# A weight load laid out in two partition halves, and a block-diagonal fill by plain copies

## The chip, the cores and the metric

The kernel runs on one core of a Trainium2 chip. The metric is the device time of one execution in microseconds; of several executions the median is given. The engines are named TensorE (PE in the rows, PEld its weight loads), VectorE (DVE), ScalarE (ACT), GpSimd (POOL) and SyncE (SP). SP and ACT issue DMAs from queues of their own (SPq, ACTq in the rows).

## What is computed

The reference has two layers. Of the first, this case needs only the beginning: a conditioned linear map whose weights are decoded for each of 128 sequences from a condition vector `mu` of 64 numbers.

```python
# mu (128, 64), W_dec (64, 129 * 30), b_dec (129 * 30), V (30, 128), x (128, 32, 128)
U = (mu @ W_dec + b_dec).reshape(B, IN_DIM + 1, K)      # IN_DIM = 128, K = 30
param = jnp.einsum('bik,kj->bij', U, V)
weight, bias = param[:, :-1, :], param[:, -1, :]
out = jnp.einsum('bsd,bde->bse', x, weight) + bias[:, None, :]
# then: x = x + mixture of 8 experts(out), top 2;  x = x + conditioned four-layer FFN(x)
```

The mixture of experts, the second layer's normalizations and embeddings and its FFN follow; the change doesn't touch them.

## The kernel before

The 4,096 tokens stand transposed, in 8 blocks (`b`) of 512. A setup stage comes first: it computes `U`, the folded expert weights `A96`, the gates of the blocks and the split weights of the FFN. Then, for each block, TensorE computes the expert layers (steps `H` and `O`), the normalizations' transposes and the FFN (`F`). The order of all this on each engine is written by hand in the strings of `ORDER`, and semaphores tie the engines together. The setup of `U`, which is ahead of `ORDER`, is written out in each engine's function.

**How `U` is made.** For each of the 30 values of k, `U[:, i, k]` is the product of `mu` with the 64 x 128 matrix `W_dec[:, i, k]`. The weights `W_dec` are 64 rows (m) of 3,840 numbers (128 values of i, 30 of k, k fastest), and 30 more for the bias column. To read them with all 128 partitions, the kernel splits each row into two halves (h) of 1,920: partition 2m + h of the tile `Wd` holds half h of row m. So one DMA (L421, `Wd<-W_dec_in`, 960 KB) fills 128 partitions. `muT` holds `mu` transposed, each row twice (partitions 2m and 2m + 1).

A product for one k has the 128 partitions as its rows of contraction and needs a 128 x 128 matrix `Wp[:, k, :]` that has, on the partitions of h = 0, the first 64 columns filled and zeros in the last 64, and on those of h = 1 the other way round. Since the two kinds of partitions alternate, the kernel builds it with a mask: `half[0]` is 1 on even partitions and 0 on odd ones, `half[1]` the reverse (loaded by a tiny DMA from an identity matrix). For each group of four k, `PIECES` names the engine that does it, "v" for DVE (L1395, L1396) and "a" for ACT (L1085, L1086); it multiplies all 128 partitions of `wd` by `half[0]` into the first 64 columns and by `half[1]` into the last 64. That is ten DVE and six ACT instructions. `wd_u`, the bias part, is loaded twice per row by ACT's queue and scaled by `half[0]` on DVE (L1398).

TensorE first runs four warm-up products (L815, on a tile filled by DVE), waits, and then runs the 30 products (L830), a transpose of `V` (L829) and two small products (L824, L826) between them. DVE and ACT add the bias column and store `U` as `Uall` (L1407, L1092). Then TensorE applies `U` to the tokens (step `tm`, L557), computes `A96` from `W1T` (step `A`, L811), and so on into the experts' layers (L642, L650).

**The queues at the start.** SP's queue issues the mask, `muT`, `Wd`, the first block of tokens, `W1T`, and then some 16 smaller and larger loads. ACT's queue issues `wd_u`, `bdec`, `V`, `keepP`, `earlyP`, then a bias column `bdec_u`. DVE and ACT wait for the semaphore `ld_wd` (48, for the three loads of SP) before their first copy. POOL has nothing to do in this part; its first step, `tcl0`, follows `U`.

Of the kernel before, what the change touches and what calls it, by code (L numbers as in the profile page):

```python
# [7 lines left out]
ALU = mybir.AluOpType  # L8
ACT = mybir.ActivationFunctionType
# [6 lines left out]
P = 128  # L16
# [21 lines left out]
def build(nc, A, out):  # L38
# [23 lines left out]
    with ExitStack() as ctx:  # L62
# [14 lines left out]
        def sems(*names):  # L77
# [46 lines left out]
        bdec = gap[:, KA:KA + KR]  # L124
        wd_u = gap[:, KA + KR:KA + 2 * KR]
        bdec_u = gap[0:KR, KA + 2 * KR:KA + 2 * KR + 1]
        half = [gap[:, KA + 2 * KR + 1 + h:KA + 2 * KR + 2 + h] for h in range(2)]
        earlyP = sb("earlyP", [P, 10 * P + 3 * NI + E + 3], stack=early)
# [38 lines left out]

        wd = Wd[:, :].rearrange("m (i k) -> m k i", k=KR)
        turned_wd = [Wp[:, :, h * DH:(h + 1) * DH] for h in range(2)]
        warmA = sb("warmA", [2, P], stack=early)  # L170
# [53 lines left out]

        ld_v, ld_wd, ld_wu, ld_bd, ld_small, ld_W1T, ld_const, ld_state = sems("ld_v", "ld_wd", "ld_wu", "ld_bd", "ld_small", "ld_W1T", "ld_const", "ld_state")
        ld_x = sems("ld_x0", "ld_x1")
# [3 lines left out]
            "ct_in", "dchain", "warm_ready", "setup0", "vt_mm", "vt_ready", "u_mm", "u_even", "u_odd", "g8_ready")  # L230
        wd_dve, wd_act, wu_ready = sems("wd_dve", "wd_act", "wu_ready")
        a_mm, a_hi, a_lo, ix_ready, pchain = sems("a_mm", "a_hi", "a_lo", "ix_ready", "pchain")
# [182 lines left out]
        def _(sp):  # L415
            def load(dst, src, s):
                sp.dma_start(dst, src).then_inc(s, 16)  # L417

            load(gap[:, KA + 2 * KR + 1:KA + 2 * KR + 3], A["keepP"][0:2, 0:2].unsqueeze(0).broadcast_to([MU, 2, 2]), ld_wd)
            load(muT[:, :], A["cond_512T"].unsqueeze(1).broadcast_to([MU, 2, B]), ld_wd)  # L420
            load(Wd[:, :], A["W_dec"][:, 0:KR * D].rearrange("m (h c) -> m h c", h=2), ld_wd)  # L421
            load(keep[0][:, :], A["xT"][:, 0:T], x_in[0])
# [118 lines left out]
        def _(pe):  # L541
# [275 lines left out]
            for k in range(KR):  # L817
                if k % 4 == 0:
                    who = PIECES[k // 4]
                    pe.wait_ge(wd_dve if who == "v" else wd_act, PIECES[:k // 4 + 1].count(who))  # L820
                if k == 28:
                    pe.wait_ge(vt_ready, 1)
                    pe.wait_ge(wu_ready, 1)
                    pe.matmul(bank[7][0:KR, 256:256 + B], wd_u, muT[:, :], start=True, stop=True)  # L824
                    pe.wait_ge(ld_small, 16)
                    pe.matmul(bank[7][0:KA, 384:384 + E], VT3, wgf, start=True, stop=True)  # L826
                if k == 20:
                    pe.wait_ge(ld_v, 32)
                    pe.transpose(bank[7][:, 384:384 + KR], Vk[:, :], ident[0:KR, 0:KR]).then_inc(vt_mm, 1)  # L829
                mm = pe.matmul(bank[k // 4][:, (k % 4) * B:(k % 4 + 1) * B], Wp[:, k, :], muT[:, :], start=True, stop=True)  # L830
                if k % 4 == 3 or k == KR - 1:
                    mm.then_inc(u_mm, 1)
# [12 lines left out]
        def _(act):  # L845
# [226 lines left out]

            load(wd_u, A["W_dec"][:, KR * D:KR * (D + 1)].unsqueeze(1).broadcast_to([MU, 2, KR]), ld_wu)
            load(bdec, A["b_dec"][:, 0:KR * D].rearrange("o (i k) -> (o i) k", k=KR), ld_bd)
# [5 lines left out]
            load(bdec_u, A["b_dec"][:, KR * D:KR * (D + 1)].rearrange("o k -> k o"), ld_bd)  # L1080
            act.wait_ge(ld_wd, 48)
            for q in range(8):
                if PIECES[q] == "a":
                    mine = slice(4 * q, min(4 * q + 4, KR))
                    act.activation(turned_wd[0][:, mine, :], wd[:, mine, :], ACT.Copy, scale=half[0])  # L1085
                    act.activation(turned_wd[1][:, mine, :], wd[:, mine, :], ACT.Copy, scale=half[1]).then_inc(wd_act, 1)  # L1086
            load(w12s[:, :], A["w12T"], ld_w[0])
# [11 lines left out]
        def _(dve):  # L1099
# [265 lines left out]
            def tcl(b):  # L1365

                dve.wait_ge(tc_hi, b + 1)
                if b >= 3:
                    dve.wait_ge(ts_stored[b % 2], 16 * ((b - 1) // 2))
                dve.wait_ge(tc_lo, b)  # L1370
# [19 lines left out]
            dve.tensor_copy(onesR[:, :], onesf[:, :])  # L1390
            dve.wait_ge(ld_wd, 48)
            for q in range(8):
                if PIECES[q] == "v":
                    mine = slice(4 * q, min(4 * q + 4, KR))
                    dve.tensor_scalar(turned_wd[0][:, mine, :], wd[:, mine, :], half[0], None, ALU.mult)  # L1395
                    dve.tensor_scalar(turned_wd[1][:, mine, :], wd[:, mine, :], half[1], None, ALU.mult).then_inc(wd_dve, 1)  # L1396
            dve.wait_ge(ld_wu, 16)
            dve.tensor_scalar(wd_u, wd_u, half[0], None, ALU.mult).then_inc(wu_ready, 1)  # L1398
            for q in range(0, 8, 2):
# [22 lines left out]
        def _(pool):  # L1422
# [53 lines left out]
            steps = {"tab": tables, "tcl": lambda i, b: tcl(b), "ix": lambda i: ixs(), "rt": root, "srt": lambda i: s_root()}  # L1476

            run(steps, ORDER["POOL"])

# [66 lines left out]
```

## Time and profile before

| | us |
|---|---|
| median of 3 runs | 432.53 (431.96 to 432.87) |
| the profiled execution | 432.53 |
| its span | 430.6 |
| TensorE busy | 412.8 (96%) |
| DVE busy | 313.0 (73%) |
| ACT busy | 291.9 (68%) |
| POOL busy | 115.1 (27%) |

The span runs from the first instruction to the last; 1.9 us of the execution lie around it. Busy shares are means over the whole span. The slices of the page divide the span into 40 parts of 10.8 us each; a digit is the busy share in tenths.

### The profile page before, as it was taken

To read this page: it belongs to the slowest core of one execution; us is meant where nothing else is said; L and a number is where in the kernel's file an instruction comes from. 1 tells how busy PE (TensorE), PEld (TensorE's weight loads), DVE (VectorE), ACT (ScalarE), POOL (GpSimd) and SP (SyncE) were. 2 spreads that over 40 slices of the span, in tenths; PEclk is the share of its full clock that TensorE was granted. 3 is DMA by queue.
4 is the path that set the end of the run, shared out by engine and by line. 5 is a ranking of instruction groups with operands and counts; after the bars stand their busy time and mean duration, and the time that the engine had idled before them with its cause. 6 is when DMAs were issued, how large, how long until landed. Compare 5 with 4: busy or idle time off the path is not lost.

```text
span 430.6 us, 5742 instructions
## 1 busy us (share of the span) xinstructions
PE 412.8 (96%) x1804; PEld 270.1 (63%) x1804; DVE 313.0 (73%) x656; ACT 291.9 (68%) x518; POOL 115.1 (27%) x122
## 2 busy tenths in 40 slices
PE   6988999999999999999999999999999999898995
PEld 3755555545566765776567655776577657677774
DVE  4897899988995587658866757677963798656643
ACT  3687867877756864677646784786578475757653
POOL 0048102443525610244153000457035031110000
PEclk9996899999999999999999999999999999999999
DMA  6986547553443341334530260336402210000000
GB/s 232 356 355 210 140 102 193 138 171 105 128 124 107 107 129 50 105 73 107 141 99 32 57 164 0 89 69 175 153 0 65 73 56 0 2 0 24 2 24 27
DMA packets 30216, 45.07 MB, mean 105 GB/s; under 512 B 3717, under 2 KB 22634, under 8 KB 29674
## 3 DMA queue, kind: packets, MB, share of 16 engines
q1 hardware_dynamic: 25792, 32.88, 26.6%
q0 software_dynamic: 3584, 10.49, 7.5%
q10 hardware_dynamic: 810, 1.33, 0.9%
q8 instruction: 15, 0.25, 0.2%
q14 instruction: 15, 0.12, 0.1%
HBM read 40.68 MB, written 4.03 MB: 104 GB/s over the span
## 4 chain that ended last, share of the span: by engine, by line
PE 77%; DVE 9%; DMA 6%; issue 3%; ACT 3%; SPq 1%; POOL 1%; DVEq 0%; ACTq 0%; POOLq 0%
PE bank L752 21%; PE bank L650 20%; PE bank L788 7%; PE bank L698 7%; PE bank L642 5%; PE bank L737 5%; DMA gwbs<-gate_w 3%; PE bank L666 2%; PE bank L705 2%; DMA t_split<-tsS 2%; PE bank L830 2%; PE bank L777 1%; DMA Wd<-W_dec_in 1%; SPq L417 1%; PE bank L711 1%
## 5 line engine op out<-in xcount | busy, mean ns | idle before, releaser
L650 PE MATMUL bank<-mG,W 128*128 128x512 f32 x256 | 121.4, 600 | 0.2 <-DVE mG L1186 0.2
L897 ACT ACTIVATE mG<-bank,keepP 128x512 f32<-128x512 f32 x128 | 85.2, 687 | 29.3 <-PE bank L642 19.1
L1460 POOL TENSOR_TENSOR rstd<-ve,mhalf 128x4 f32<-128x4 f32 x24 | 32.7, 1364 | 206.3 <-DVE ve L1201 206.2
L1186 DVE TENSOR_TENSOR mG<-mG,gwbs 128x1024 f32<-128x1024 f32 x64 | 77.3, 1218 | 3.0 <-DMA gwbs<-gate_w 2.5
L650 PEld LDWEIGHTS bank<-mG,W 128*128 128x128 f32 x256 | 48.0, 192 | 40.0 <-issue 35.6
L642 PE MATMUL bank<-ts,A 96*128 96x512 f32 x128 | 64.5, 546 | 1.4 <-DVE A L1308 0.7
L962 ACT ACTIVATE G<-bank,keepP 128x512 f32<-128x512 f32 x48 | 32.1, 691 | 27.9 <-PE bank L752 27.8
L1441 POOL DMA_INDIRECT gp<-pgb_in,ixall x32 | 35.7, 1114 | 26.6 <-issue 9.2
L752 PE MATMUL bank<-hB_h,h2w_h 128*128 128x512 f32 x96 | 39.8, 414 | 0.0
L752 PE MATMUL bank<-hA_h,h1w_h 128*128 128x512 f32 x96 | 38.7, 403 | 0.0
L1444 POOL DMA_INDIRECT gcm<-ctm,ixcm x32 | 35.4, 1108 | 9.7 <-issue 9.4
L752 PE MATMUL bank<-hB_l,h2w_h 128*128 128x512 f32 x96 | 37.7, 393 | 0.0
L752 PE MATMUL bank<-hA_l,h1w_h 128*128 128x512 f32 x96 | 37.6, 392 | 0.0
L642 PEld LDWEIGHTS bank<-ts,A 96*128 96x128 f32 x128 | 24.4, 196 | 20.0 <-issue 12.1
L1271 DVE TENSOR_TENSOR hC_l<-G,hC_h 128x1024 fp32r<-128x1024 f32 x12 | 14.7, 1224 | 29.0 <-ACT hC_h L987 26.0
L954 ACT ACTIVATE G<-bank,hs 128x512 f32<-128x512 f32 x24 | 16.5, 687 | 12.8 <-PE bank L737 12.7
L1258 DVE SCALAR_TENSOR_TENSOR G<-G,bank 128x512 f32<-128x512 f32 x24 | 16.4, 684 | 9.0 <-ACT G L954 8.4
L752 PEld LDWEIGHTS bank<-hA_h,h1w_h 128*128 128x128 f32 x96 | 18.0, 188 | 5.1 <-issue 1.0
L752 PEld LDWEIGHTS bank<-hB_h,h2w_h 128*128 128x128 f32 x96 | 18.1, 188 | 5.0 <-issue 1.4
L752 PEld LDWEIGHTS bank<-hB_l,h2w_h 128*128 128x128 f32 x96 | 18.1, 188 | 4.7 <-issue 1.0
L1271 DVE TENSOR_TENSOR hB_l<-G,hB_h 128x1024 fp32r<-128x1024 f32 x12 | 14.5, 1221 | 8.8 <-ACT hB_h L987 8.6
L737 PE MATMUL bank<-fin_h,w_h 128*128 128x512 f32 x48 | 20.8, 432 | 0.0
(241 smaller groups left out, 775.8 us busy)
## 6 DMA issues: line engine op xcount, KB each, us to landing
gwbs<-gate_w SPq DMA_DIRECT2D x32, 512.0 KB
keep<-xT_in SPq DMA_DIRECT2D x8, 256.0 KB, 6.1
outT<-keep SPq DMA_DIRECT2D x8, 256.0 KB, 2.0
t_split<-tsS SPq DMA_DIRECT2D x7, 192.0 KB
ts<-t_split SPq DMA_DIRECT2D x7, 192.0 KB
W1T<-W1T_in SPq DMA_DIRECT2D x1, 1024.0 KB, 10.5
W<-W2T_in SPq DMA_DIRECT2D x1, 1024.0 KB, 13.3
hs<-h1T_in SPq DMA_DIRECT2D x1, 1024.0 KB, 11.6
```

Source lines behind the costliest of these rows:

```text
L642: pe.matmul(HM[n % 2][:, :], A96[:, c * P:(c + 1) * P], ts[b % 2][:, :], start=True, stop=True).then_inc(h_mm, 1)
L650: mm = pe.matmul(OACC[:, :], W2[:, e * HC + c, :], mG[n % NMG][:, c, :], start=False, stop=(e == E - 1 and c == HC - 1))
L698: mm = pe.matmul(XL[:, :], wmix[:, m, :], src[:, :], start=False, stop=(m == 3))
L737: mm = pe.matmul(FB[use % 3][:, :], w12[a][:, w_, k * P:(k + 1) * P], fin[x_][:, :], start=(n == 0), stop=(n == end))
L752: mm = pe.matmul(FB[use % 3][:, :], w[a][:, kc, c * P:(c + 1) * P], src[x_][:, kc, :], start=(kc == 0 and n == 0), stop=(kc == FC - 1 and ...
L788: mm = pe.matmul(tail_bank(j, FC + k), w[a][:, kc, c * P:(c + 1) * P], src[x_][:, kc, j.cols], start=(kc == 0 and n == 0), stop=(kc == FC ...
L897: act.activation(mG[e % NMG][:, c % HC, :], HM[n % 2][:, :], ACT.Gelu, bias=b1c[:, c:c + 1]).then_inc(m_gelu, 1)
L962: act.activation(G[:, k % FC, :], FB[(b * USES + FC + k) % 3][:, :], ACT.Gelu, scale=fsc[:, k + FC:k + FC + 1])\
L1186: dve.tensor_tensor(mine, mine, gate.unsqueeze(1).broadcast_to([P, HC, TT, P]), ALU.mult).then_inc(m_q, 1)
L1441: pool.indirect_dma_start(out=gp[b % 2][:, t, :], out_offset=None, in_=A["pgb"], in_offset=bass.IndirectOffsetOnAxis(ap=ixall[:, 0, j:j + ...
L1444: pool.indirect_dma_start(out=gcm[b % 2][:, t, :], out_offset=None, in_=CT, in_offset=bass.IndirectOffsetOnAxis(ap=ixcm[:, j:j + 1].bitcas ...
L1460: step(pool.tensor_tensor(rstd[:, n, :], ve[:, n, :], mhalf[:, :], ALU.pow))
```

## The change

The tile `Wd` gets its two halves in two blocks of partitions: row m of half 0 on partition m, of half 1 on partition 64 + m. The source of the DMA is read in the order (h, m, c) for it; it is still one DMA into 128 partitions. `muT` is loaded by two DMAs, one for each block of 64 partitions, now by ACT's queue. With the halves in blocks the mask is not needed: each copy takes 64 partitions of one half to their 64 columns, without a scale. The other two blocks of `Wp` are zeros that POOL writes once, with two fills of 64 partitions x 1,920 elements; the copies wait for them (`wp_zero`). `wd_u` is loaded on 64 partitions, not scaled, and its product has 64 rows of contraction. The load of the mask goes, and so does the semaphore `ld_wu`. One guard around a wait in the DVE step `tcl` goes too; it was always true for the blocks for which DVE runs the step.

```diff
-        wd = Wd[:, :].rearrange("m (i k) -> m k i", k=KR)
-        turned_wd = [Wp[:, :, h * DH:(h + 1) * DH] for h in range(2)]
+        halves = (slice(0, MU), slice(0, DH)), (slice(MU, P), slice(DH, D))
+        wd = [Wd[rows, :].rearrange("m (i k) -> m k i", k=KR) for rows, _ in halves]
+        turned_wd = [Wp[rows, :, cols] for rows, cols in halves]
...
-            load(gap[:, KA + 2 * KR + 1:KA + 2 * KR + 3], A["keepP"][0:2, 0:2].unsqueeze(0).broadcast_to([MU, 2, 2]), ld_wd)
-            load(muT[:, :], A["cond_512T"].unsqueeze(1).broadcast_to([MU, 2, B]), ld_wd)
-            load(Wd[:, :], A["W_dec"][:, 0:KR * D].rearrange("m (h c) -> m h c", h=2), ld_wd)
+            load(Wd[:, :], A["W_dec"][:, 0:KR * D].rearrange("m (h c) -> h m c", h=2), ld_wd)
             load(keep[0][:, :], A["xT"][:, 0:T], x_in[0])
...
-                    pe.wait_ge(wu_ready, 1)
-                    pe.matmul(bank[7][0:KR, 256:256 + B], wd_u, muT[:, :], start=True, stop=True)
+                    pe.matmul(bank[7][0:KR, 256:256 + B], wd_u, muT[0:MU, :], start=True, stop=True)
...
-            load(wd_u, A["W_dec"][:, KR * D:KR * (D + 1)].unsqueeze(1).broadcast_to([MU, 2, KR]), ld_wu)
+            for at in (0, MU):
+                load(muT[at:at + MU, :], A["cond_512T"], ld_wd)
+            load(wd_u, A["W_dec"][:, KR * D:KR * (D + 1)], ld_wd)
...
-            act.wait_ge(ld_wd, 48)
+            act.wait_ge(ld_wd, 64)
+            act.wait_ge(wp_zero, 2)
...
-                    act.activation(turned_wd[0][:, mine, :], wd[:, mine, :], ACT.Copy, scale=half[0])
-                    act.activation(turned_wd[1][:, mine, :], wd[:, mine, :], ACT.Copy, scale=half[1]).then_inc(wd_act, 1)
+                    act.activation(turned_wd[0][:, mine, :], wd[0][:, mine, :], ACT.Copy)
+                    act.activation(turned_wd[1][:, mine, :], wd[1][:, mine, :], ACT.Copy).then_inc(wd_act, 1)
...
-            dve.wait_ge(ld_wd, 48)
+            dve.wait_ge(ld_wd, 64)
+            dve.wait_ge(wp_zero, 2)
...
-                    dve.tensor_scalar(turned_wd[0][:, mine, :], wd[:, mine, :], half[0], None, ALU.mult)
-                    dve.tensor_scalar(turned_wd[1][:, mine, :], wd[:, mine, :], half[1], None, ALU.mult).then_inc(wd_dve, 1)
-            dve.wait_ge(ld_wu, 16)
-            dve.tensor_scalar(wd_u, wd_u, half[0], None, ALU.mult).then_inc(wu_ready, 1)
+                    dve.tensor_copy(turned_wd[0][:, mine, :], wd[0][:, mine, :])
+                    dve.tensor_copy(turned_wd[1][:, mine, :], wd[1][:, mine, :]).then_inc(wd_dve, 1)
...
+            pool.memset(Wp[0:MU, :, DH:D], 0.0).then_inc(wp_zero, 1)
+            pool.memset(Wp[MU:P, :, 0:DH], 0.0).then_inc(wp_zero, 1)
+            pool.wait_ge(wp_zero, 2)
             run(steps, ORDER["POOL"])
```

What stands on SP at the program's start, as a difference (`gap` is the tile that holds the mask and some small vectors, `keep` a block of tokens):

```order
-L417 DMA gap<-keepP_in 128x1x2
-L417 DMA muT<-cond_512T_in 128x1x128
 L417 DMA Wd<-W_dec_in 128x1x1920
 L417 DMA keep<-xT_in 128x512
```

The load of `Wd` is now the first DMA of SP's queue; the row gives the destination's sizes, which have not changed.

On ACT, before (`hs` is the tile in which `Wp` lies):

```order
L1071 DMA gap<-W_dec_in 128x1x30
L1071 DMA gap<-b_dec_in 128x30
L1071 DMA Vk<-V_in 30x128
L1071 DMA keepP<-keepP_in 128x166
L1071 DMA earlyP<-earlyP_in 128x1315
L1079 ACT_TABLE_LOAD
L1079 ACTIVATE warmA<-onesf 2x64
L1071 DMA gap<-b_dec_in 30x1
L1085 ACTIVATE hs<-Wd,gap 128x4x64
L1086 ACTIVATE hs<-Wd,gap 128x4x64
```

On ACT, in the changed kernel:

```order
L1068 DMA muT<-cond_512T_in 64x128 x2
L1068 DMA gap<-W_dec_in 64x30
L1068 DMA gap<-b_dec_in 128x30
L1068 DMA Vk<-V_in 30x128
L1068 DMA keepP<-keepP_in 128x166
L1068 DMA earlyP<-earlyP_in 128x1315
L1078 ACT_TABLE_LOAD
L1078 ACTIVATE warmA<-onesf 2x64
L1068 DMA gap<-b_dec_in 30x1
L1085 ACTIVATE hs<-Wd 64x4x64
L1086 ACTIVATE hs<-Wd 64x4x64
```

Two loads of `muT` stand ahead of the others, and the copies read `Wd` alone, on 64 partitions.

## Rows read from the trace of the kernel before

**Rows 1.** The page: span, busy times, TensorE's busy tenths in 40 slices.
```profile
span 430.6 us, 5742 instructions
...
PE 412.8 (96%) x1804; PEld 270.1 (63%) x1804; DVE 313.0 (73%) x656; ACT 291.9 (68%) x518; POOL 115.1 (27%) x122
...
PE   6988999999999999999999999999999999898995
```

**Rows 2.** Chain of waits, 0 to 60 us: start us, us, what.
```profile
0.73 0.70 SPq L417
...
2.34 5.69 DMA Wd<-W_dec_in
...
8.05 0.46 DVE hs L1395
8.52 0.38 DVE hs L1396
...
13.91 1.98 PE bank L830 x16
```

**Rows 3.** Windows: length, busy PE, PEld, DVE, ACT, POOL, clock, DMA share, GB/s.
```profile
20.00:24.00 4.00, 4.00 (x49) 3.21 (x49) 3.70 (x12) 2.98 (x8) 2.26 (x4) 1.00 1.02 424
...
6.00:9.00 3.00, 0.32 (x2) 0.00 (x1) 0.94 (x3) 0.95 (x2) 0.00 (x0) 1.00 0.97 352
...
34.00:36.00 2.00, 1.10 (x5) 0.60 (x4) 1.80 (x5) 1.07 (x3) 1.65 (x3) 0.86 0.41 129
36.00:45.00 9.00, 8.45 (x15) 4.07 (x15) 6.54 (x9) 7.38 (x11) 7.48 (x6) 0.50 0.78 260
...
105.60:105.70 0.10, 0.10 (x1) 0.00 (x0) 0.10 (x1) 0.10 (x1) 0.00 (x0) 1.00 0.51 123
...
156.00:156.10 0.10, 0.10 (x1) 0.00 (x0) 0.10 (x1) 0.10 (x1) 0.00 (x0) 1.00 1.16 451
```

**Rows 4.** DMA view, 154.8 to 157 us: the store of `outT`.
```profile
DMA packets 145, 0.27 MB, mean 123 GB/s; under 512 B 16, under 2 KB 16, under 8 KB 144
```

**Rows 5.** DMA view, 105.2 to 106.3 us: three loads of `OG`.
```profile
DMA packets 120, 0.05 MB, mean 45 GB/s; under 512 B 24, under 2 KB 120, under 8 KB 120
```

**Rows 6.** Timeline: start us, us, engine, line, operation, tiles (idle before, releaser).
```profile
3.63 0.43 SPq L417 DMA_DIRECT2D W1T<-W1T_in  x1
...
3.80 0.40 ACTq L1071 DMA_DIRECT2D gap<-b_dec_in  x1
...
19.00 0.24 PEld L811 LDWEIGHTS bank<-W1T,gap 128*96 128x96 f32 x2
```

**Rows 7.** DMA issues: KB each, us from issue to landing.
```profile
W1T<-W1T_in SPq DMA_DIRECT2D x1, 1024.0 KB, 10.5
...
gap<-b_dec_in ACTq DMA_DIRECT2D x1, 0.1 KB, 8.6
```

**Rows 8.** Timeline, TensorE: warm-up, first product of `U`, L650 at two clock levels.
```profile
3.31 0.34 PEld L815 LDWEIGHTS bank<-Uall 128*128 128x128 f32 x1 [0.52 <-issue]
...
5.30 0.19 PEld L815 LDWEIGHTS bank<-Uall 128*128 128x128 f32 x1 [0.24 <-issue]
...
9.03 4.70 PE L830 MATMUL bank<-muT,hs 128*128 128x128 f32 x40 [2.71 <-DVE hs L1396]
...
41.41 3.62 PE L650 MATMUL bank<-mG,W 128*128 128x512 f32 x4
...
46.13 1.88 PE L650 MATMUL bank<-mG,W 128*128 128x512 f32 x4
```

**Rows 9.** Timeline, DVE, ACT and POOL: fills, copies and POOL's first operation.
```profile
0.90 0.48 DVE L1382 MEMSET Uall<- 128x512 f32 x1 [0.90 <-PEq L1534]
...
8.73 0.77 ACT L1086 ACTIVATE hs<-Wd,gap 128x256 f32<-128x256 f32 x1
...
11.78 0.24 DVE L1398 TENSOR_SCALAR gap<-gap 128x30 f32<-128x30 f32 x1
...
21.49 1.25 POOL L1454 TENSOR_TENSOR ts<-tT,ts 32x512 fp32r<-32x512 f32 x1 [21.06 <-ACT ts L857]
```

More of the change, by code:

```diff
@@ L124, in build @@
         bdec = gap[:, KA:KA + KR]
-        wd_u = gap[:, KA + KR:KA + 2 * KR]
+        wd_u = gap[0:MU, KA + KR:KA + 2 * KR]
         bdec_u = gap[0:KR, KA + 2 * KR:KA + 2 * KR + 1]
-        half = [gap[:, KA + 2 * KR + 1 + h:KA + 2 * KR + 2 + h] for h in range(2)]
         earlyP = sb("earlyP", [P, 10 * P + 3 * NI + E + 3], stack=early)
@@ L222, in build @@
         CT = nc.dram_tensor("ctm", [A["ctg"].shape[0] * A["msg"].shape[0], 3 * P], F32, kind="Internal").ap()
-        ld_v, ld_wd, ld_wu, ld_bd, ld_small, ld_W1T, ld_const, ld_state = sems("ld_v", "ld_wd", "ld_wu", "ld_bd", "ld_small", "ld_W1T", "ld_const", "ld_state")
+        ld_v, ld_wd, ld_bd, ld_small, ld_W1T, ld_const, ld_state = sems("ld_v", "ld_wd", "ld_bd", "ld_small", "ld_W1T", "ld_const", "ld_state")
         ld_x = sems("ld_x0", "ld_x1")
@@ L230, in build @@
             "ct_in", "dchain", "warm_ready", "setup0", "vt_mm", "vt_ready", "u_mm", "u_even", "u_odd", "g8_ready")
-        wd_dve, wd_act, wu_ready = sems("wd_dve", "wd_act", "wu_ready")
+        wd_dve, wd_act, wp_zero = sems("wd_dve", "wd_act", "wp_zero")
         a_mm, a_hi, a_lo, ix_ready, pchain = sems("a_mm", "a_hi", "a_lo", "ix_ready", "pchain")
@@ L1367, in tcl @@
                 dve.wait_ge(tc_hi, b + 1)
-                if b >= 3:
-                    dve.wait_ge(ts_stored[b % 2], 16 * ((b - 1) // 2))
+                dve.wait_ge(ts_stored[b % 2], 16 * ((b - 1) // 2))
                 dve.wait_ge(tc_lo, b)
```

## The prediction

> **What bounds the kernel now.** Read the page first [rows 1]. The span is 430.6 us and TensorE is busy for 96% of it; only the first slices and two near the end are below nine tenths. So whatever delays TensorE at the start comes out at the end almost one for one. The change touches nothing but the first 18 us, so the second view is the chain of waits over that stretch [rows 2]. It begins at 0.73 us with two small loads that SP issues, then comes the load of `Wd` (issued at 2.34, landed 5.69 us later, at 8.03), then two DVE copies (0.46 and 0.38), and from 9.03 on TensorE's products for `U` (L830), one behind the other, of which the later part still takes 1.98 us from 13.91. TensorE has nothing else to do before that load: its first product, at 9.03, has 2.71 us of idle time ahead of it, so the warm-up ended at 6.3 [rows 8]. Of that time of `Wd` the reader should note that it is not only latency: 960 KB have to be moved.
>
> The third view is the DMA. In the stretch 20 to 24 us the 16 DMA engines are full (share 1.02) and move 424 GB/s [rows 3], which is 26.5 GB/s for each of them.
>
> **The load of `Wd`, the term that decides.** Before, the source is read in the order (m, h, c), with outermost size 64, into 128 partitions. After, it is (h, m, c), with outermost size 2, into the same 128 partitions. The order of SP shows one row for it in either kernel, but what it reads first has changed. How many engines a transfer uses can be read from the trace. Every transfer ends with some packets of a few bytes, which the page counts under 512 B. The store of `outT`, 128 partitions of 2 KB, stands almost alone at 154.8 to 157: 145 packets, 16 of them small [rows 4]. Three loads of `OG`, outermost size 8, stand at 105.2 to 106.3: 120 packets, of which 96 are data (32 for each load) and 24 small, 8 for each load [rows 5]. The shares in short windows say the same: 0.51 while `OG` is loaded, 1.16 for `outT` (over 1 since the packets' times overlap) [rows 3]. I read this as one small packet for each engine in use, and the number of engines as bounded by the outermost size: 16 and 8. With an outermost size of 2 the 960 KB would go through 2 of the 16 engines.
>
> The Trainium skill, "DMA: Bandwidth & Descriptors", section "Why a DMA increments its semaphore by 16 and not by 1", has it as a rule: the number of engines is the largest up to 16 that divides the slowest dimension of both sides, which is 2 here. By that rule the sum is the forecast; by the 128 partitions of the destination alone it would be that of the first rival. The trace agrees, with its 16 and 8.
>
> The price. Each of the two engines moves 491.5 KB in place of 61.4 KB, so 430.1 KB more; at 26.5 GB/s that is 16.2 us. SP's queue loses the two small loads ahead of `Wd`, so it is issued at 0.73 in place of 2.34, 1.6 us earlier [rows 2]. The rest of the 5.69 us (start, and the packets of ACT's queue on the same engines) stays. Landing: 0.73 + 5.69 + 16.2 = 22.6 us, against 8.03, so **+14.6 us**. From below: two engines that run as in the best short window (451/16 = 28.2 GB/s) [rows 3] make it 15.3 - 1.6 = 13.7. From above: 352 GB/s, as over 6 to 9 us, is 22 GB/s each [rows 3], and makes it 19.5 - 1.6 = 17.9. I take the 26.5, from the longest full stretch.
>
> **Who is late behind it.** SP's other loads queue on all 16 engines, so their shares on these two stand behind `Wd` and land up to 14.6 us later too. `W1T` (issued 3.63, 10.5 to landing, so 14.1) would be there at 28.7; its first use is at 19.00 [rows 6, 7], and that moves to about 36. It stays covered, with 7 us of slack in place of 5; the loads behind it have later uses. Were that cover gone, nothing beyond the 14.6 could come of it, since everything shifts by the same backlog.
>
> **TensorE's clock.** TensorE would idle from 6.3 to 23.6 us. The granted clock was 0.50 (1.2 GHz) over 36 to 45 us, behind a stretch in which TensorE was busy 1.10 of 2 us, and it was 1.00 (2.4 GHz) over 6 to 9 us, the idle time behind the warm-up included [rows 3]. At the kernel's start, after no work at all, the weight loads of the warm-up have gaps of 0.52 us at 3.31 and 0.24 at 5.30 [rows 8], which looks like the lower level for the first 3 us of work. At the lower level four matmul records of L650 take 3.62 us, at the upper 1.88 [rows 8]. An idle time of 17 us resembles the kernel's start, so I expect the `U` products (8 us of TensorE in all) to begin at the lower level. With 3 us there the loss is 1.5, with 8 us it is 4 or more (work that takes 8 at full speed would take up to 15.5 if none of it ran fast); I take 5 us at the lower level, **+2.5 us**, nearer the start's row than the dip's.
>
> The Trainium skill, "TensorE: Matmul & The Clock Gate", section "What's actually happening", says that the throttled state is the default and that activity releases it. With it the term is 2.5, without it 0. The rows of the start and of 36 to 45 us agree; the 2.7 us of idle time that cost nothing neither speak for nor against it.
>
> **The other edits.** ACT's queue issues three loads where it issued one (`muT` twice, then `wd_u`); SP took 0.70 us to issue such a small load [rows 2], so the two more cost some 1.4 us of issuing. The slowest small load of this queue, the bias column `bdec_u`, was issued at 3.80 and took 8.6 us [rows 6, 7]; with the 1.4 it lands by 14, and all that ACT issues ahead of it no later: 0 under a wait to 22.6. ScalarE's table load and its warm-up copy move back as much, and nobody waits for them before `Wd`. The ten DVE copies and six ACT copies stay in number and in elements per partition (256), with 64 partitions in place of 128 and no scale. Only the first two DVE copies lie on the path: 0.46 and 0.38. For a plain copy on 64 partitions the nearest rows are DVE's 0.24 us for 30 elements and ACT's 0.77 for 256 [rows 9]; so two of them are between 0.4 us less and 0.7 more on the path, and I take the 0.46 of the same length: 0. The DVE scaling of `wd_u` (0.24 us) lay at 11.78 beside TensorE's work: 0 [rows 9]. The two POOL fills are 1,920 elements each. The DVE fill of 512 elements took 0.48 (so 1.8 for 1,920), the POOL operation on 512 elements 1.25 (so 4.7) [rows 9]; both together end between 4.1 and 9.9 us, 12 us or more ahead of `Wd`: 0. POOL's own first work was at 21.49 and is not held up.
>
> **Further down** everything is the same work. One thing could give some back: by 36 us plus the shift, the initial loads no longer compete with `gate_w` and `t_split`, and the 0.50 stretch need not come back at the same place, since it depends on how the small TensorE work of 30 to 36 us falls. I take 0 for it, and give it a rival.
>
> **The sum.** The profiled execution took 432.53 us (430.6 of span and 1.9 around it), which is the median of the three runs. 432.5 + 14.6 + 2.5 = 449.6, say **449.5 us**.
>
> **The rivals.**
> First, faster: the load spreads over 16 engines after all, because the destination still has 128 partitions. Then `Wd` lands 1.6 us earlier, at 6.4, and if the POOL fills end near their lower bound (4.1) all of it arrives at the end: 430.9 us. Against it stand the small packets [rows 4, 5]. Chance 0.04.
> Second, POOL as the bound: 16 engines, and fills that end at 9.9, 1.9 us behind the old landing: 434.4 us. It decides from fills of more than 3.7 us each. Chance 0.03.
> Third, two engines and a long lower level: the whole of the `U` phase and the small products behind it at 1.2 GHz, as 36 to 45 us were, some 14 us of TensorE time at half speed: 447.1 + 7 = 454 us. For it: the 0.50 before lasted over the whole 36 to 45 us although TensorE was busy 8.45 of them [rows 3]. Chance 0.15.
> Fourth, two engines and the dip of 36 to 45 gone. By the windows it lasted at least 9.6 us (9 at 0.50, and 0.56 of the 2 at 0.86), so about 4.8 to gain; ACT was busy 7.38 of those 9 us [rows 3], which would leave 1.6 if ACT then set the pace. I put it at 4, nearer the first: 445.5 us. Chance 0.18.
>
> **How the numbers follow.** The forecast has 0.60, the rivals 0.04, 0.03, 0.15 and 0.18. The predicted time is the forecast's. The range covers forecast, third and fourth rival with the bounds of the transfer (-0.9 and +3.3): 443.0 to 456.0; outside are the first two rivals, and the case in which the transfer's upper bound and the long lower level meet, or its lower bound and a dip that gives all of its 4.8 us back. A measurement of this kernel can tell about 0.2%, 0.9 us, from no change. Faster: the first rival, 0.04. Within 0.2%: 0.01, a mixture of the first two. Slower: 0.95.
>
> **What would show it.** Right: the landing of `Wd` at some 22 us from issue, a DMA share near 2/16 = 0.13, with some 53 GB/s, in the last microseconds before it lands (the other 14 engines go on with the loads queued behind it and run dry), TensorE's first L830 near 23.6, and a granted clock of 0.50 there. Wrong: `Wd` landed within 6 us of its issue (then the first two rivals), or DVE's first copy released by POOL (then the second). The forecast fails if the two engines are not two, or if something later than 40 us makes up for the lost time, which nothing in the page suggests with TensorE at nine tenths throughout.

## The result, and the profile after

| | before | after |
|---|---|---|
| median, us | 432.33 | 455.48 (453.87 to 456.99) |
| ratio, with its 95% interval | 1 | 1.0534 (1.0492 to 1.0575) |
| the profiled execution, us | 432.53 | 456.51 |
| its span, us | 430.6 | 454.7 |
| landing that releases the first copy, us | 8.03 | 29.95 |
| first product of `U` on TensorE, us | 9.03 | 30.91 |
| first L642 (L640 after), us | 35.27 | 59.46 |

The 432.33 is the median of four executions of the kernel before, the three behind the 432.53 among them. The change makes the kernel 5.3% slower, 23.2 us by the medians and 24.1 us by the two spans. The forecast was 449.5, in a range of 443.0 to 456.0.

The page of the kernel after, against [rows 1]: span, busy TensorE, its busy tenths and its clock in slices of 11.4 us, and the packets of the whole execution.

```profile
span 454.7 us, 5746 instructions
...
PE 414.7 (91%) x1804; PEld 272.5 (60%) x1804; DVE 314.6 (69%) x655; ACT 292.0 (64%) x518; POOL 118.5 (26%) x124
...
PE   4029889999999999999999999999999999899996
...
PEclk9559969999999999999999999999999999999998
...
DMA packets 30010, 45.06 MB, mean 99 GB/s; under 512 B 3511, under 2 KB 22428, under 8 KB 29468
```

TensorE's busy time grew by 1.9 us only (412.8 to 414.7), and its share fell from 96% to 91%: the lost time is idle time, and it stands in the second and third slice. The clock fell in the same slices.

The chain of waits, 0 to 60 us (start, us, what), against [rows 2]:

```profile
1.96 27.98 DMA gap<-W_dec_in
29.97 0.39 DVE hs L1395
30.37 0.41 DVE hs L1396
...
30.91 6.94 PE bank L827 x40
...
38.03 1.98 PE bank L827 x16
...
59.46 0.80 PE bank L640
```

Where `Wd` stood with 5.69 us there is now a wait of 27.98. The view names `wd_u` (`gap<-W_dec_in`), the last issued of the four loads that share the semaphore `ld_wd`; which of the four came last it can't tell. The experiment with one token (below), where `wd_u` has a semaphore of its own, names `Wd` itself at 30.10. TensorE's first 40 products take 6.94 us in place of 4.70 [rows 8]; the next 16 take 1.98 as before.

The windows (length, busy PE, PEld, DVE, ACT, POOL, clock, DMA share, GB/s), against [rows 3]:

```profile
14.00:18.00 4.00, 0.00 (x0) 0.00 (x0) 0.00 (x0) 0.00 (x0) 0.00 (x0) 0.50 0.14 53
30.00:36.00 6.00, 5.08 (x25) 5.12 (x26) 4.95 (x11) 4.83 (x10) 0.00 (x0) 0.53 1.01 373
60.00:70.00 10.00, 9.45 (x20) 4.69 (x19) 6.72 (x10) 8.10 (x12) 8.01 (x6) 0.51 0.80 257
```

From 14 to 18 us no engine computes, and 2 of the 16 DMA engines (a share of 0.14, 53 GB/s) work. The clock is at its lower level when the products start. The last row is the dip to half speed that stood at 36 to 45 us before; it has moved with the work, and it was not saved.

The timeline of SP's and ACT's queues (start, us, queue, line, what), against [rows 6]:

```profile
0.72 0.75 SPq L417 DMA_DIRECT2D Wd<-W_dec_in  x1
0.74 1.20 ACTq L1068 DMA_DIRECT2D muT<-cond_512T_in  x2
...
1.96 0.62 ACTq L1068 DMA_DIRECT2D gap<-W_dec_in  x1
2.13 0.56 SPq L417 DMA_DIRECT2D W1T<-W1T_in  x1
...
2.76 3.97 SPq L417 DMA_DIRECT2D G<-keepB_in  x3
...
8.43 4.11 SPq L417 DMA_DIRECT2D iota<-iota_in  x2
```

`Wd` is issued first, at 0.72. Then SP's own issuing slows down: three small loads of `G` took it 3.97 us, two of `iota` 4.11.

The DMA view up to 32 us (KB each, us from issue to landing), against [rows 7]:

```profile
W1T<-W1T_in SPq DMA_DIRECT2D x1, 1024.0 KB, 30.6
...
gap<-b_dec_in ACTq DMA_DIRECT2D x1, 0.1 KB, 20.4
```

`W1T` lands at 2.13 + 30.6 = 32.7; its first use is at 43.12, so it stays covered. So the whole time is accounted for: 21.9 us at the landing (29.95 against 8.03), 2.2 in the first 40 products (6.94 against 4.70), and from there nothing is lost or regained: the first L640, at 59.46, is 24.2 us later than the first L642 of the kernel before, and the end is 24.1 later. In the timeline of the kernel before, that product is

```profile
35.27 1.11 PE L642 MATMUL bank<-ts,A 96*128 96x512 f32 x2 [0.75 <-DVE A L1308]
```

### The profile page after: what moved, and what is told of

Its sections match the earlier page's. It is cut to its first block, busy times and chain, and to the rows that moved or that the text cites. A ratio compares the mean times of both kernels' runs of the same rounds, so it can differ in the third digit from the quotient of the medians.

```text
span 454.7 us, 5746 instructions
## 1 busy us (share of the span) xinstructions
PE 414.7 (91%) x1804; PEld 272.5 (60%) x1804; DVE 314.6 (69%) x655; ACT 292.0 (64%) x518; POOL 118.5 (26%) x124
## 2 busy tenths in 40 slices
DMA packets 30010, 45.06 MB, mean 99 GB/s; under 512 B 3511, under 2 KB 22428, under 8 KB 29468
## 3 DMA queue, kind: packets, MB, share of 16 engines
q0 software_dynamic: 3584, 10.49, 7.2%
## 4 chain that ended last, share of the span: by engine, by line
PE 78%; DVE 8%; DMA 7%; ACT 3%; issue 2%; POOL 1%; ACTq 0%; DVEq 0%
PE bank L648 21%; PE bank L750 20%; PE bank L786 6%; PE bank L696 6%; PE bank L640 6%; DMA gap<-W_dec_in 6%; PE bank L735 5%; PE bank L664 2%; PE bank L827 2%; PE bank L703 2%; PE bank L775 1%; DMA gwbs<-gate_w 1%; ACT mG L894 1%; PE bank L628 1%; PE bank L709 1%
## 5 line engine op out<-in xcount | busy, mean ns | idle before, releaser
L1458 POOL TENSOR_TENSOR rstd<-ve,mhalf 128x4 f32<-128x4 f32 x24 | 32.7, 1363 | 206.1 <-DVE ve L1201 206.0
L640 PE MATMUL bank<-ts,A 96*128 96x512 f32 x128 | 64.5, 547 | 1.8 <-DVE A L1308 1.0
L640 PEld LDWEIGHTS bank<-ts,A 96*128 96x128 f32 x128 | 24.5, 197 | 20.3 <-issue 11.1
L827 PE MATMUL bank<-muT,hs 128*128 128x128 f32 x60 | 9.7, 332 | 24.5 <-DVE hs L1396 24.5
L827 PEld LDWEIGHTS bank<-muT,hs 128*128 128x128 f32 x60 | 9.2, 244 | 24.9 <-issue 24.9
## 6 DMA issues: line engine op xcount, KB each, us to landing
W1T<-W1T_in SPq DMA_DIRECT2D x1, 1024.0 KB, 30.6
```

The costliest lines, as they stand in the source:

```text
L640: pe.matmul(HM[n % 2][:, :], A96[:, c * P:(c + 1) * P], ts[b % 2][:, :], start=True, stop=True).then_inc(h_mm, 1)
L1458: step(pool.tensor_tensor(rstd[:, n, :], ve[:, n, :], mhalf[:, :], ALU.pow))
```

## The experiments

Three questions were open: whether the order of the source alone does it, why two engines cost 21.9 us and not 14.6, and whether the rest of the change is free or a gain once the load is wide again.

**1. The one token alone.** The kernel before, with nothing changed but the order of the source. Its output is wrong, since `U` is made from misplaced rows; only its time is used.

```diff
-load(Wd[:, :], A["W_dec"][:, 0:KR * D].rearrange("m (h c) -> m h c", h=2), ld_wd)
+load(Wd[:, :], A["W_dec"][:, 0:KR * D].rearrange("m (h c) -> h m c", h=2), ld_wd)
```

> The kernel before with one token changed: the source of Wd is read as (h, m, c). All else, the masked copies, the loads of muT and of the mask, is as before; so the weights stand on other partitions than the masks and muT assume, and U is computed from misplaced rows. Theory: this alone makes the load use 2 engines, Wd lands near 31 us (1.6 us later than in the changed kernel, since two small loads are ahead of it), time 455 to 458. Rival (the other edits carry a part of the loss): the time is clearly under that of the changed kernel, by what they cost.

Measured: 456.67 us, ratio 1.0535 (1.0488 to 1.0582), the same as the whole change. Its chain of waits:

```profile
2.34 27.76 DMA Wd<-W_dec_in
```

Issued as late as before (2.34) and landed 27.76 us later in place of 5.69. It landed at 30.10, only 0.15 us behind the 29.95 of the changed kernel, where it was issued 1.6 us earlier. The packets tell how. Here are the page's rows of the kernel before, and of this one:

```profile
DMA packets 30216, 45.07 MB, mean 105 GB/s; under 512 B 3717, under 2 KB 22634, under 8 KB 29674
```

```profile
DMA packets 30202, 45.07 MB, mean 99 GB/s; under 512 B 3703, under 2 KB 22620, under 8 KB 29660
```

The bytes are the same, and 14 small packets are gone: by the reading of [rows 4, 5], one for each engine that a load uses, the load of `Wd` went from 16 engines to 2. This is what the Trainium skill, "DMA: Bandwidth & Descriptors", section "Why a DMA increments its semaphore by 16 and not by 1", gives for a slowest dimension of 2; the trace agrees with 3717 - 3703 = 14. One token carries the whole loss.

**2. The load wide again, everything else of the change kept.** Two loads of 64 rows each; the waits on `ld_wd` go from 64 to 80.

```diff
-load(Wd[:, :], A["W_dec"][:, 0:KR * D].rearrange("m (h c) -> h m c", h=2), ld_wd)
+load(Wd[0:MU, :], A["W_dec"][:, 0:KR * DH], ld_wd)
+load(Wd[MU:P, :], A["W_dec"][:, KR * DH:KR * D], ld_wd)
```

> The changed kernel, with the one load of Wd as two loads of 64 rows each (one for each half, into the same partitions as in the changed kernel). Each load's outermost size is 64 on both sides. Theory (the engines in use follow the outermost size): both loads use 16 engines, Wd lands near 7.2 us, the first L830-type product starts near 8.2, no idle time at the lower clock, time 431.0 to 432.0. Rival (the block layout, the strided source or the masks' replacement is what is slow, whatever the number of engines): Wd lands near 30 us again and the time stays near 455.

Measured: 436.15 us, ratio 1.0057 (1.0032 to 1.0082). Of the 5.3% all but 0.6% is back, but it isn't faster than before, as it was expected to be (431.0 to 432.0 us). The chain of waits, and TensorE's timeline (with the idle time ahead and its releaser):

```profile
2.24 7.28 DMA gap<-W_dec_in
```

```profile
10.49 6.33 PE L828 MATMUL bank<-muT,hs 128*128 128x128 f32 x40 [3.97 <-DVE hs L1397]
```

The loads of `Wd` took 5.6 us to land, so the second one, issued near 1.3, was there near 7. But the copies started at 9.54, with the last of the small loads of ACT's queue: `wd_u`, 7.5 KB, took 7.28 us beside a full `Wd`. Before, it was issued 1.6 us ahead of `Wd` and took 2.2. Behind it the clock had fallen, and 40 products took 6.33 us. The condition of the copies has become wider (it now includes `muT` and `wd_u`), and this costs 1.5 us and the clock.

**3. Between 2 and 16 engines.** `Wd` in two loads as above, the rows dealt out in four or eight blocks by `"(m a) c -> a m c"`, so that the outermost size is 4 or 8; `muT` and `wd_u` in the same way. A third kernel, made later, has `"(a m) c -> a m c"` with a=4 for `Wd` alone, on top of the kernel of experiment 5.

```diff
+load(Wd[0:MU, :], A["W_dec"][:, 0:KR * DH].rearrange("(m a) c -> a m c", a=4), ld_wd)
+load(Wd[MU:P, :], A["W_dec"][:, KR * DH:KR * D].rearrange("(m a) c -> a m c", a=4), ld_wd)
```

> The changed kernel with two loads of Wd whose outermost size is 4 (rows m = 4 m' + a in the order a, m'), and muT and wd_u loaded in the same row order. Theory: 4 engines, 245.8 KB each. If an engine moves what it moved in the changed kernel (23.5 us more for 430.1 KB more, 18.3 GB/s), Wd lands at 0.73 + 5.7 + 10.1 = 16.5 us and the time is 432.3 + 8.5 + 2 for the clock = 443. If it moves 26.5 GB/s, as I had put it, it lands at 13.4 and the time is near 439. Rival (the source's order is slow as such): near 455.

> As the run with outermost size 4, with 8. Theory: 8 engines, 122.9 KB each: Wd lands at 0.73 + 5.7 + 3.4 = 9.8 us at 18.3 GB/s for an engine, at 8.7 with 26.5; the time is 434 or 433, if the clock stays up in the wait, which ends 1 to 2 us later than before. Rival: near 455.

> The kernel with muT ahead of Wd on SP, with only the two loads of Wd rewritten so that their outermost dimension is 4 (rows split in four blocks, same bytes and same packets); muT and wd_u stay as they are. It is the point at 4 engines without the small loads on the same few engines. Theory: each of four engines carries a quarter of the 491 KB that one of two carries half of, so Wd takes about 7.5 to 11 us where the 2 engines of the changed kernel took 28; first product near 15 to 19 us, time 439 to 444 us. Rival: the 28.77 us of the earlier run with 4 engines was not due to the small loads, and the rate of an engine with this few neighbours is much lower than priced; then the first product stays past 24 us and the time over 447 us.

| outermost | median, ratio (interval) | packets under 512 B | first product |
|---|---|---|---|
| 2 (after) | 455.48, 1.0534 (1.0492 to 1.0575) | 3511 | 30.91 |
| 4, (m a) | 452.29, 1.0422 (1.0379 to 1.0466) | 3481 | 28.77 |
| 8, (m a) | 440.56, 1.0158 (1.0114 to 1.0202) | 3501 | 16.58 |
| 4, (a m) | 435.23, 1.0066 (1.0036 to 1.0096) | 3541 | 10.04 |
| 64 (experiment 2) | 436.15, 1.0057 (1.0032 to 1.0082) | 3541 | 10.49 |

Fewer engines are slower, among the kernels that really use fewer. Both (m a) kernels missed their expected times (452.29 against 443 or 439, 440.56 against 434 or 433). The rival, a source order that is slow as such (near 455 for both), would fit the 452.29 but not the 440.56. The counts fit one packet for each engine of each load: the kernel after has 2 for `Wd`, 32 for `muT`, 16 for `wd_u`, together 50; five loads of 4 have 20, so 30 fewer, 3481; five of 8 have 40, so 10 fewer, 3501. But the price isn't in proportion. Four engines with 245.8 KB each should be 7.0 us later than sixteen (184.3 KB more at 26.5 GB/s), and the first product was 18.3 later; eight should be 2.3 later and were 6.1. The windows of the kernel with four show why this is not a plain queue:

```profile
10.00:12.00 2.00, 0.00 (x0) 0.00 (x0) 0.00 (x0) 0.00 (x0) 0.00 (x0) 0.80 1.09 178
12.00:14.00 2.00, 0.00 (x0) 0.00 (x0) 0.00 (x0) 0.00 (x0) 0.00 (x0) 0.50 1.14 179
```

All 16 engines have packets under way (1.09, 1.14), yet together move 178 GB/s, where a full stretch moved 424 [rows 3]. So the engines are taken, but not by bytes. Narrow loads and the wide ones behind them may hold each other up, but this isn't shown: experiment 5 has such a stretch with wide loads of `Wd` and `muT` too. And three kinds of load were narrowed at once, so these two points can't be used as a price for each engine.

The third kernel was meant to be the clean point, and it missed its forecast of 439 to 444 by being as fast as 16 engines. Its count says why: 3541, not 3541 - 24. It used all 16 engines. My reading is this: rows in four blocks that follow each other, (a m), are one dimension of 64 again, since the source's rows are equally spaced, while rows dealt out, (m a), can't be merged. By these counts it is not the text of the pattern that decides but what is left of it after merging. A clean point at 4 engines wasn't measured.

**4. Where the 7.3 us more than forecast come from.** In the changed kernel, ACT waits for `ld_wd` to reach 64 before its later loads (first kernel), SP does so behind `Wd` (second), or both do (third).

```diff
+act.wait_ge(ld_wd, 64)
 load(bdec, A["b_dec"][:, 0:KR * D].rearrange("o (i k) -> (o i) k", k=KR), ld_bd)
```

```diff
 load(Wd[:, :], A["W_dec"][:, 0:KR * D].rearrange("m (h c) -> h m c", h=2), ld_wd)
+sp.wait_ge(ld_wd, 64)
 load(keep[0][:, :], A["xT"][:, 0:T], x_in[0])
```

> The changed kernel, with ACT's queue held: behind muT and wd_u it waits for all of ld_wd before it issues bdec, V, keepP, earlyP and bdec_u. Theory A (the 7.3 us by which Wd landed later than I had put it are packets of ACT's queue that take turns with those of Wd on the two engines): Wd's load is done 22 to 24 us after the start in place of 29.95. Theory B (they come from the loads of SP that stand behind Wd, through contention of the other 14 engines): no change, 29 to 30 us. The total time is not the measure here, since bdec and the others now come later: 447 to 452 by A, 456 or more by B.

> The changed kernel, with SP's queue held: behind Wd it waits for all of ld_wd before it issues the first block of tokens, W1T and all others. Theory A (ACT's packets): Wd lands at 28 to 30 us as before. Theory B (SP's other loads): at 22 to 24 us. Both may have a share; the landings of this run and of the one with ACT held tell it. Time 455 or more by A, 448 to 452 by B.

> The changed kernel with both waits at once: SP issues the load of Wd and then waits until ld_wd has reached 64 before its next load, and ACT issues muT twice and wd_u and then waits for the same count before the load of bdec. Beside Wd nothing is left on the DMA engines but muT and wd_u. Theory: the loss of 21.9 us before the first copy is two parts, the two engines' own rate (the 14.6 us of the forecast's term) and the loads that share those two engines (7.3 us). Then the release of the first copy comes at about 22 to 23 us here, as against 29.95 in the changed kernel, 26.17 with ACT held alone and 25.2 with SP held alone. Rival: the two engines' own rate was priced too low, and the other loads cost less than the two single runs say; then the release comes at 24.5 to 25.5. The time says little, since every held load lands late: 447 to 457 us.

| held | first copy released at | median, ratio (interval) |
|---|---|---|
| nothing (after) | 29.95 | 455.48, 1.0534 (1.0492 to 1.0575) |
| ACT | 26.17 | 456.92, 1.0538 (1.0489 to 1.0588) |
| SP | 25.20 | 452.40, 1.0434 (1.0383 to 1.0486) |
| both | 22.19 | 452.79, 1.0453 (1.0386 to 1.0519) |

The chains of waits with ACT held, with SP held and with both held, and the DMA view of the last from 7 to 22 us:

```profile
1.96 24.21 DMA gap<-W_dec_in
```

```profile
1.96 23.24 DMA gap<-W_dec_in
```

```profile
1.96 20.23 DMA gap<-W_dec_in
```

```profile
DMA packets 118, 0.79 MB, mean 52 GB/s; under 512 B 14, under 2 KB 16, under 8 KB 118
```

Alone, two engines move 52 GB/s, 26 each, where the forecast had taken 26.5; and the release comes at 22.19, as the theory had it (22 to 23), not at 24.5 or later. So the own rate of the two engines gives 14.2 us of the loss (22.19 - 8.03), and the other loads, which are all issued after `Wd`, give 7.8 (29.95 - 22.19). ACT's loads cost 3.8 of it and SP's 4.8 when the other's are there; together 8.6, a little more than the 7.8 of both. Neither theory of the first two runs holds alone: 26.17 and 25.20 lie between what the two had for each. The single packets in the trace show how `Wd` loses the time. With both held, 14 of its 128 packets of 7,680 B start in every 2 us from 8 to 20 us, and each takes 0.29 us. In the changed kernel it is 7 to 14 from 4 to 28 us, and those of 4 to 12 us take 0.44 on average. That later packets take turns with `Wd`'s on its two engines fits this, but the records don't name the engine, so a slowing by the traffic of the other 14 isn't ruled out. The times hardly fall, since the held loads then land late themselves: with ACT held, the next wait in the chain is one of 8.20 us for `b_dec`. With SP held, SP issued the three loads of `G` in 0.87 us in place of 3.97, and with the one token of experiment 1 they took 7.42: the slow issuing comes with the narrow transfer.

**5. Is the rest of the change a gain, once the load is wide?** First `muT`'s two loads go ahead of two loads of `Wd` on SP, and `wd_u` gets a semaphore of its own, which TensorE waits for where it needs it.

```diff
-load(Wd[:, :], A["W_dec"][:, 0:KR * D].rearrange("m (h c) -> h m c", h=2), ld_wd)
+for at in (0, MU):
+    load(muT[at:at + MU, :], A["cond_512T"], ld_wd)
+load(Wd[0:MU, :], A["W_dec"][:, 0:KR * DH], ld_wd)
+load(Wd[MU:P, :], A["W_dec"][:, KR * DH:KR * D], ld_wd)
...
-for at in (0, MU):
-    load(muT[at:at + MU, :], A["cond_512T"], ld_wd)
-load(wd_u, A["W_dec"][:, KR * D:KR * (D + 1)], ld_wd)
+load(wd_u, A["W_dec"][:, KR * D:KR * (D + 1)], ld_wu)
```

> The two-loads version (16 engines), with muT's two loads on SP ahead of Wd, as before the change, and wd_u under a semaphore of its own that only TensorE's product for the bias waits for. In the two-loads version DVE's first copy was released by wd_u's load at 9.5 us, not by Wd. Theory (small loads of ACT's queue that are issued beside Wd wait for their turn between its packets): this version waits for Wd again, which lands near 8.3, the first product of U comes at 9.2 at the upper clock level, and the time is 432 to 433, within 0.2% of before. Rival (the copies or the fills cost it): near 435, as the two-loads version.

Measured: 435.28 us, ratio 1.0035 (1.0008 to 1.0063). `Wd` landed at 9.60, 1.6 us later than before and 1.3 later than expected, and the products took 6.33 as in experiment 2. The copies waited for `Wd` again, as the theory had it, but `Wd` itself was slow. The windows from 8 to 9 us, of the kernel before and of this one:

```profile
8.00:9.00 1.00, 0.00 (x0) 0.00 (x1) 0.94 (x3) 0.95 (x2) 0.00 (x0) 1.00 0.96 323
```

```profile
8.00:9.00 1.00, 0.00 (x0) 0.00 (x0) 0.00 (x0) 0.00 (x0) 0.00 (x0) 1.00 1.06 199
```

All 16 engines are under way in both, but here they move 199 GB/s in place of 323. Why is open: the two loads, the order of the source and the POOL fills differ from the kernel before, and no run left out one of them alone. In the timeline of TensorE:

```profile
10.57 6.33 PE L831 MATMUL bank<-muT,hs 128*128 128x128 f32 x40 [4.05 <-DVE hs L1398]
```

The next kernel adds two warm-up products to it; another one only lengthens the warm-up of the changed kernel, to 30 products.

```diff
-WARM = (T, T, T, T // 2)
+WARM = (T, T, T, T, T, T // 2)
```

```diff
-WARM = (T, T, T, T // 2)
+WARM = (T,) * 30
```

> The kernel with muT ahead of Wd on SP, and two more warm-up products of 512 columns on TensorE (0.86 us each at the full clock), so that the idle time before the first product of L831 is about 2.3 us instead of 4.05. Theory (the clock's fall in the idle time cost that version 1.6 us, 6.33 for 40 products as against 4.70): the 40 products take 4.70 us again, the granted clock stays at 1.00 from 10 to 14 us, and the time comes 1.6 us below that version: 433 to 434 us, within 0.2% of before. Rival: the gain is given back elsewhere, as with 30 warm-up products, where the 40 products took 4.70 too and the time didn't fall; then 435 us.

> The changed kernel with 30 warm-up products of 512 columns in place of 3.5, so that TensorE has work until near 29 us. Theory (the idle time let the clock fall, and that cost 2.2 us): the granted clock is 1.00 at 31 us, the first 40 records of the U products take 4.7 us in place of 6.9, and the time falls by 2.2 to near 453. Rival (those products were slow for another reason, such as the DMA traffic beside them): they stay at 6.9 and the time near 455.5.

Measured: 434.54 us, 1.0021 (0.9995 to 1.0048) with two more; 457.92 us, 1.0558 (1.0518 to 1.0597) with 30 in the changed kernel. TensorE's timelines:

```profile
10.25 4.70 PE L831 MATMUL bank<-muT,hs 128*128 128x128 f32 x40 [0.83 <-DVE hs L1398]
```

```profile
30.36 4.70 PE L827 MATMUL bank<-muT,hs 128*128 128x128 f32 x40 [0.65 <-DVE hs L1396]
```

In both the 40 products ran at the upper level, 4.70 us as before: the idle time was the cause of the slow ones. The gain at the end is smaller than the 1.6 or 2.2 us at the start. With two more products the clock fell later in the profiled execution. Four products of L812 that took 1.96 us without them took 3.57:

```profile
24.36 3.57 PE L812 MATMUL bank<-W1T,gap 128*96 128x512 f32 x4
```

But this was the slowest of twelve executions (436.60 us; the others 433.13 to 436.01), so the fall need not stand in the others. By the ratios (1.0035 and 1.0021) the time fell by 0.6 us, within what the intervals allow. With 30, the first L640 came 2.8 us earlier and the span of the profiled execution fell by 1.5 to 453.2, though the spans of all executions overlap (452.7 to 454.1 with 30, 452.0 to 455.1 in the changed kernel). In the profiled one, 4.5 us of the execution lay outside the span in place of 1.8. I have no row for those 2.7 us; whether the warm-up would pay in this kernel stays open.

The last one puts one half of `muT` and of `Wd` on each queue; against the changed kernel, the first lines are SP's and those behind the dots ACT's.

```diff
-load(Wd[:, :], A["W_dec"][:, 0:KR * D].rearrange("m (h c) -> h m c", h=2), ld_wd)
+load(muT[0:MU, :], A["cond_512T"], ld_wd)
+load(Wd[0:MU, :], A["W_dec"][:, 0:KR * DH], ld_wd)
...
-for at in (0, MU):
-    load(muT[at:at + MU, :], A["cond_512T"], ld_wd)
-load(wd_u, A["W_dec"][:, KR * D:KR * (D + 1)], ld_wd)
+load(muT[MU:P, :], A["cond_512T"], ld_wd)
+load(Wd[MU:P, :], A["W_dec"][:, KR * DH:KR * D], ld_wd)
+load(wd_u, A["W_dec"][:, KR * D:KR * (D + 1)], ld_wu)
```

> Candidate: all edits of the change are kept, Wd comes as two plain loads of 64 rows (16 engines each), one per queue and each behind one half of muT: SP issues muT's lower half and Wd's lower half, ACT muT's upper half, Wd's upper half and then wd_u, which has a semaphore of its own. Theory: the issue of the second Wd load is about 1 us earlier than with both on SP, so that Wd lands at 8.3 to 8.8 instead of 9.6 us; the idle time of TensorE before its first product is then near 3 us, between the 2.71 that kept the clock and the 4.05 that did not. 432.0 to 434.5 us, within 0.2% of the kernel before in the middle. Rival: the bytes and not the issue set the landing (Wd, muT, bdec, V and the weights share the 16 engines from about 2.6 us); then Wd lands at 9.4 to 9.8 and the time is that of the run with both on SP, ratio 1.0035.

Measured: 434.95 us, ratio 1.0047 (1.0024 to 1.0070). At the start it did better than expected (`Wd` landed at 8.00), but the time lies above the expected 432.0 to 434.5; it gave it back:

```profile
8.97 4.70 PE L829 MATMUL bank<-muT,hs 128*128 128x128 f32 x40 [1.51 <-DVE hs L1398]
13.61 0.24 PE L828 MATMUL bank<-keepP,Vk 30*128 30x30 f32 x1
13.78 2.05 PE L829 MATMUL bank<-muT,hs 128*128 128x128 f32 x16
17.72 0.38 PE L823 MATMUL bank<-muT,gap 64*30 64x128 f32 x2 [1.89 <-issue]
```

The first product is at 8.97, as early as before (9.03), at the full clock. But the small loads behind ACT's half of `Wd` are late now. The bias column `bdec_u` was issued at 5.41 in place of 3.80 and took 10.0 us in place of 8.6 [rows 6, 7]. The waits of 8 to 20 us for it in this kernel (in all, times, longest), which were 0.7 and 0.5 before:

```profile
ACT Uall L1094 <- DMA gap<-b_dec_in: 3.7, 1, 3.7
DVE Uall L1407 <- DMA gap<-b_dec_in: 3.3, 1, 3.3
```

DVE waits 3.3 us for `b_dec`, so its later copy of `VT3` is late, and TensorE idles 1.89 us ahead of L823 (the view names no releaser for it; that it is this copy, I conclude from the order on DVE). After that the clock falls: two products of L810 at 20.99 took 2.02 us in place of the 1.10 of the kernel before, where they stood at 19.00. No version of the change came out faster than the kernel before; the nearest one can't be told from it.

## Why the prediction was right or wrong, step by step

- **What bounds the kernel: right.** A delay ahead of TensorE's first product came out at the end one for one: 24.2 us at the first L640, 24.1 at the end.
- **Two engines in place of sixteen: right.** Share 0.14, 53 GB/s, 14 small packets fewer with the one token, and that token alone gives ratio 1.0535.
- **The price of the load, +14.6 us: the step that failed.** It measured 21.9, beyond the upper bound of 17.9. The rate was right (26 GB/s for each engine, and 14.2 us when the two are left alone, issued early). What failed is the sentence that the rest of the 5.69 us, "the packets of ACT's queue on the same engines" among it, stays. A load that is under way for 28 us in place of 5.7 meets everything that is issued meanwhile, and that was worth 7.8 us. The prediction let SP's later loads queue behind `Wd`; holding them back brought the release 4.8 us forward, so they do not simply stand behind it. And beside the other loads the 1.6 us for the earlier issue did not show: with the one token alone, issued 1.6 us later, the load landed 0.15 us later.
- **Who is late behind it: right.** `W1T` lands at 32.7 (28.7 forecast), 10 us ahead of its use.
- **TensorE's clock, +2.5 us: right, 2.2 measured.** The lower level stood when the products began, as the Trainium skill has it in "TensorE: Matmul & The Clock Gate", section "What's actually happening" (throttled by default, released by activity); the trace agrees, with 0.50 from 14 to 18 us and 0.53 from 30 to 36.
- **The other edits, 0: right for the path of this kernel.** The first two copies took 0.39 and 0.41 in place of 0.46 and 0.38; the two POOL fills took 1.69 us each and ended at 4.16, at the lower bound; `bdec_u` landed at 4.90 + 20.4 = 25.3, not by 14 as the text said, and was covered only because `Wd` was later still. Experiments 2 and 5 show that this zero holds only under the cover of a late `Wd`: with a wide load the same edits came out at ratios of 1.0021 to 1.0057, by where the small loads stand, and only the 1.0021, which had two more warm-up products, can't be told from no change.
- **Nothing further down: right.** The dip to half speed came again at 60 to 70 us.
- **The rivals.** The first two fell with the release at 29.95. The fourth (dip gone) fell with the dip. The third gave 454 us, close to the 455.5, for another reason: it wanted 7 us from a long lower level, and the clock cost 2.2; the missing time was in the transfer.
- **The range: one case is put on the wrong side.** The transfer's lower bound with a dip that gives all of its 4.8 us back is 449.6 - 0.9 - 4.8 = 443.9, which lies inside the 443.0 to 456.0 and not outside.

The measured time is inside the range partly by luck. The forecast was 6 us too low, and 455.5 is covered only because the range had been opened for the third rival.

## What to carry to other kernels

When a DMA's access pattern is rewritten, look at the outermost size that is left after merging, on both sides: it sets how many engines work, and the small packets counted by the page show it for each load. A load on few engines can cost more than its bytes over their rate: here the loads issued after it, on either queue, added 7.8 us to 14.2, and issuing slowed too. So price it with its neighbours. And a semaphore shared by several loads makes the slowest small one of them the condition, which matters as soon as the large one is fast.

## What the hardware did that I had not expected

- Loads issued after a narrow one, from either queue, made it later by 7.8 us, on a wait of 20.2 us without them.
- The issuing of a small load takes longer while a narrow load is under way: three loads of `G` took SP 1.30 us before, 3.97 after, and 0.87 when they were held until `Wd` had landed.
- One DVE cast of 2 x 128 elements took 1.47 us beside a POOL fill (1.69 us), and 0.21 without it. The timeline of the kernel before, and of the one after:

```profile
2.77 0.21 DVE L1390 CAST onesR<-onesf 2x128 fp32r<-2x128 f32 x1
```

```profile
2.77 1.47 DVE L1389 CAST onesR<-onesf 2x128 fp32r<-2x128 f32 x1
```

  It lay off the path here. That POOL's fill is the cause was not tried by itself.
- The clock after idle time is no matter of its length alone. It stayed up over 2.71 us before, 1.51 with both queues and 0.83 with the longer warm-up, and fell over 3.97 and 4.05; but with the (a m) blocks it fell over 2.59 (40 products in 6.33 us). In that run the warm-up itself had come late to the upper level: its weight loads still stood 0.52 us apart at 6.73,

```profile
6.73 0.33 PEld L816 LDWEIGHTS bank<-Uall 128*128 128x128 f32 x1 [0.52 <-issue]
```

  where before they were 0.24 apart from 5.30 on [rows 8]. The kernel with both queues had the same late warm-up, and kept the clock over 1.51 us.
